# Batch 0's y from rounded high and low parts, the gates in the group norm's load, the row sums later

### What is the reference?

```python
def reference(x, ctx, g_xattn, g_ffn, Wt, Wp, Wg, Wz, gn_w, gn_b, W_base, b_base, W_router, A_stack, B_stack):
    # x, ctx: (8, 256, 1024) float32
    x = x + tanh(g_xattn) * attention(layernorm(x), ctx, ctx, ...)
    x = x + tanh(g_ffn) * ffn(layernorm(x), ...)
    return x

def attention(q, k, v, Wt, Wp, Wg, Wz, gn_w, gn_b):
    t, p, g = Wt @ v, Wp @ q, Wg @ k                      # per batch, 256 x 1024
    att = sum over a group of 32 channels of p * g        # one number per group
    y = blockdiag(Wz) @ (att * t)
    return groupnorm(y, 8 groups) * gn_w + gn_b + v       # v is ctx

def ffn(h, ...):                                          # 8 experts of rank 16, top 2
    return h @ W_base.T + b_base + 2 * lora(h, top2(softmax(h @ W_router.T)))
```

### What was edited?

- Batch 0's y is made from split operands: ScalarE rounds M and both halves of ctx to high parts, VectorE makes the low parts of M and of the first half, GpSimd that of the second half. TensorE then runs six groups of four passes (`y_part`), in the order in which the parts are made, and the row sums' product (`ctx_rows`) stands behind the fourth group.
- The product that forms M stands one quarter of the scores earlier. ScalarE makes the row sums behind the high parts, both scalings of the scores next, then the four copies of y, then the tanh of the gates.
- The gates have no broadcast load of their own; the host places them beside the group norm's columns, and one later load brings both.
- The low parts of ctx lie where batch 1's ctx is loaded, so that load waits for batch 0's y.

```diff
             def load_ctx(b, t):
                 if not is_batch(b, 1):
                     sp.wait_ge(y_done, count(PAIRS, b, 0))
+                if is_batch(b, 1):
+                    sp.wait_ge(y_done, PAIRS)
...
-            sp.dma_start(gates[:, :], g_both.partition_broadcast(P)).then_inc(small_loaded, 16)
...
-            sp.dma_start(gn_wb[:, :, :], gn_cols).then_inc(gn_loaded, 16)
+            sp.dma_start(small[:, :], small_cols).then_inc(small_loaded, 16)
...
# GpSimd
             pool.wait_ge(consts_ready, 1)
+            pool.wait_ge(first_hi_ready, T)
+            nc.gpsimd.tensor_tensor(cs[1][:, 1, :], ctx_of(0, 1), cs[0][:, 1, :].bitcast(F32),
+                                    ALU.subtract).then_inc(first_lo_ready[1], 1)
             rstd_x(0)
...
-            pool.wait_ge(wm_hi, 1)
-            nc.gpsimd.tensor_tensor(w_m[1][:, :, :], w_m_full[:, :, :], w_m[0][:, :, :].bitcast(F32),
-                                    ALU.subtract).then_inc(wm_ready, 1)
...
# ScalarE
                 .then_inc(wm_copied, 1)
+            act.wait_ge(wm_copied, 1)
+            nc.scalar.activation(w_m[0][:, :, :], w_m_full[:, :, :], ACT.Copy).then_inc(wm_hi, 1)
+            for t in range(T):
+                wait_ctx(act, 0, t)
+                nc.scalar.activation(cs[0][:, t, :], ctx_of(0, t), ACT.Copy).then_inc(first_hi_ready, 1)
             act.wait_ge(ident_ready, 1)
             for t in range(T):
                 ctx_sum(0, t, fin[:, :])
                 ctx_column(0, t)
+            for t in range(T):
+                scale_s(0, t)
+            for n in range(PAIRS):
+                y_copy(0, n)
             act.wait_ge(small_loaded, 16)
             nc.scalar.activation(tg[:, :], gates[:, :], ACT.Tanh).then_inc(tanh_done, 1)
-            y_copy(0, 0)
             act.wait_ge(tanh_done, 1)
             act.wait_ge(c_sum_ready, T)
             nc.scalar.activation(fin[:, :], ctx_of(0, 1), ACT.Copy, scale=tg[:, 0:1]).then_inc(ctx_scaled, 1)
-            scale_s(0, 0)
-            y_copy(0, 1)
-            scale_s(0, 1)
-            y_copy(0, 2)
-            y_copy(0, 3)
-            act.wait_ge(wm_copied, 1)
-            nc.scalar.activation(w_m[0][:, :, :], w_m_full[:, :, :], ACT.Copy).then_inc(wm_hi, 1)
...
# VectorE
+            dve.wait_ge(wm_hi, 1)
+            nc.vector.tensor_tensor(w_m[1][:, :, :], w_m_full[:, :, :], w_m[0][:, :, :].bitcast(F32),
+                                    ALU.subtract).then_inc(wm_ready, 1)
+            dve.wait_ge(first_hi_ready, 1)
+            nc.vector.tensor_tensor(cs[1][:, 0, :], ctx_of(0, 0), cs[0][:, 0, :].bitcast(F32),
+                                    ALU.subtract).then_inc(first_lo_ready[0], 1)
             for t in range(T):
                 x_stat(0, t)
...
# TensorE
+            def y_part(k, a, c):
+                pe.wait_ge(first_hi_ready, k + 1)
+                for n in range(PAIRS):
+                    m, h = n // HALVES, n % HALVES
+                    last = nc.tensor.matmul(y_bank[n][:, :], w_m[a][:, k, m * P:(m + 1) * P],
+                                            cs[c][:, k, h * NF:(h + 1) * NF],
+                                            start=(k, a, c) == (0, 0, 0), stop=(k, a, c) == (T - 1, 0, 1))
+                    if (k, a, c) == (T - 1, 0, 1):
+                        last.then_inc(y_done, 1)
...
-                if q == QUARTERS - 2:
+                if q == QUARTERS - 3:
                     pe.wait_ge(wt_loaded, 16)
...
-            pe.wait_ge(wm_copied, 1)
-            for t in range(T):
-                wait_ctx(pe, 0, t)
-            early_y(0, 0)
-            early_y(0, 1)
+            pe.wait_ge(wm_hi, 1)
+            y_part(0, 0, 0)
+            pe.wait_ge(wm_ready, 1)
+            y_part(0, 1, 0)
+            pe.wait_ge(first_lo_ready[0], 1)
+            y_part(0, 0, 1)
+            y_part(1, 0, 0)
             ctx_rows(0)
-            early_y(0, 2)
-            early_y(0, 3)
+            y_part(1, 1, 0)
+            pe.wait_ge(first_lo_ready[1], 1)
+            y_part(1, 0, 1)
             pe.wait_ge(wp_loaded, 16)
             early_weighted(0)
```

More of the change, by code:

```diff
@@ L32, with gated_block_kernel @@
 WARM = 9
-def gated_block_kernel(nc, x, ctx, x_cols, ctx_cols, g_both, wt, wp_t, wg, wz_t, gn_cols,
+def gated_block_kernel(nc, x, ctx, x_cols, ctx_cols, wt, wp_t, wg, wz_t, small_cols,
                        w_ext_t, b_base, b_stack_t, out):
@@ L137, in gated_block_kernel @@
         minus_half = sb("minus_half", [P, T])
-        gates = sb("gates", [P, 2])
+        small = sb("small", [P, 2 * T + 2])
+        gn_wb = small[:, 0:2 * T].rearrange("p (w t) -> p w t", w=2)
+        gates = small[:, 2 * T:2 * T + 2]
         tg = sb("tg", [P, 2])
-        gn_wb = sb("gn_wb", [P, 2, T])
         gn_tg = sb("gn_tg", [P, 2, T])
@@ L187, in gated_block_kernel @@
         small_loaded = sem("small_loaded")
-        gn_loaded = sem("gn_loaded")
         wz_cleared = sem("wz_cleared")
@@ L229, in gated_block_kernel @@
         c_lo_ready = sem("c_lo_ready")
+        first_hi_ready = sem("first_hi_ready")
+        first_lo_ready = [sem(f"first_lo{t}_ready") for t in range(T)]
         c_sum_ready = sem("c_sum_ready")
@@ L1059, in _ @@
             dve.wait_ge(tanh_done, 1)
-            dve.wait_ge(gn_loaded, 16)
+            dve.wait_ge(small_loaded, 16)
             nc.vector.tensor_scalar(gn_tg[:, :, :], gn_wb[:, :, :], tg[:, 0:1], None, ALU.mult)\
@@ L1546 @@
     columns = [np.asarray(a).reshape(a.shape[0], a.shape[1], 4, -1, P).transpose(0, 2, 4, 3, 1) for a in (x, ctx_4096)]
+    gn_cols = np.stack([L0_xattn_gn_w, L0_xattn_gn_b]).reshape(2, -1, P).transpose(2, 0, 1)
+    gates = np.concatenate([g_xattn, g_ffn])
     arrays = {
-        "x": x, "ctx": ctx_4096, "x_cols": columns[0], "ctx_cols": columns[1], "g_both": np.concatenate([g_xattn, g_ffn]),
+        "x": x, "ctx": ctx_4096, "x_cols": columns[0], "ctx_cols": columns[1],
         "wt": L0_xattn_Wt, "wp_t": np.asarray(L0_xattn_Wp).T, "wg": L0_xattn_Wg,
         "wz_t": np.asarray(L0_xattn_Wz).reshape(groups, cg, cg).transpose(0, 2, 1),
-        "gn_cols": np.stack([L0_xattn_gn_w, L0_xattn_gn_b]).reshape(2, -1, P).transpose(2, 0, 1),
+        "small_cols": np.concatenate([gn_cols.reshape(P, -1), np.broadcast_to(gates, (P, 2))], axis=1),
         "w_ext_t": w_rows.T, "b_base": L0_ffn_b_base,
```

### Where does the old version spend its time?

The page is one execution under the profiler, slowest core; times in us unless marked ns, Lnnn a source line. Parts: engine busy times, 40 slices in busy tenths (PEclk is TensorE's granted clock), DMA queues, the critical chain, the costliest instruction groups (busy, mean ns, idle before and its releaser), DMA issues.

```text
span 366.6 us, 6245 instructions
## 1 busy us (share of the span) xinstructions
PE 360.8 (98%) x2146; PEld 342.7 (93%) x2146; DVE 238.0 (65%) x715; ACT 169.2 (46%) x278; POOL 178.9 (49%) x116
## 2 busy tenths in 40 slices
PE   8999999998999999999999999999999999999996
PEld 8675989996999999998999999999999999999996
DVE  1388978997797646957489465894569755553401
ACT  1649885624943473425734457244654341044030
POOL 0047999159518841385506835079331880032410
PEclk9999999999999999999999999999999999999999
DMA  7999923217231660318304081133703110001103
GB/s 270 351 385 385 388 94 139 92 58 288 115 114 60 182 221 1 116 57 276 125 13 158 32 294 74 57 114 116 277 7 114 58 60 0 2 17 41 59 0 114
DMA packets 20866, 48.80 MB, mean 133 GB/s; under 512 B 2160, under 2 KB 6384, under 8 KB 20848
## 3 DMA queue, kind: packets, MB, share of 16 engines
q1 hardware_dynamic: 20528, 48.54, 37.1%
q10 hardware_dynamic: 320, 0.03, 0.1%
HBM read 40.18 MB, written 8.39 MB: 132 GB/s over the span
## 4 chain that ended last, share of the span: by engine, by line
PE 76%; DVE 8%; POOL 5%; SPq 4%; DMA 4%; ACT 1%; issue 1%; DVEq 0%
PE bank L1209 58%; PE bank L1219 8%; PE bank L1325 5%; POOL w_ext_lo L511 5%; DMA w_ext_raw<-in_w_ext_t 4%; PE bank L1295 3%; DVE x_stats L827 1%; DVE xt_lo L978 1%; DVE x L958 1%; DVE x_w L848 1%; DVE cs_lo L870 1%; DVE x_stats L964 1%; DVE cd_lo L864 1%; DVE xd_lo L854 1%; PE bank L1265 1%
## 5 line engine op out<-in xcount | busy, mean ns | idle before, releaser
L1209 PE MATMUL bank<-w_ext_hi,xt_hi 128*128 128x384 f32 (+1 forms) x384 | 131.3, 342 | 0.0
L1209 PE MATMUL bank<-w_ext_lo,xt_hi 128*128 128x384 f32 (+1 forms) x384 | 129.2, 336 | 0.0
L1209 PE MATMUL bank<-w_ext_hi,xt_lo 128*128 128x384 f32 (+1 forms) x384 | 129.2, 336 | 0.0
L1209 PEld LDWEIGHTS bank<-w_ext_hi,xt_hi 128*128 128x128 f32 x384 | 72.2, 188 | 0.4
L1209 PEld LDWEIGHTS bank<-w_ext_hi,xt_lo 128*128 128x128 f32 x384 | 72.2, 188 | 0.3
L1209 PEld LDWEIGHTS bank<-w_ext_lo,xt_hi 128*128 128x128 f32 x384 | 72.1, 188 | 0.0
L505 POOL TENSOR_TENSOR fin<-fin,resid 128x1024 f32<-128x1024 f32 x15 | 35.9, 2393 | 26.0 <-ACT fin L665 19.7
L665 ACT ACTIVATE fin<-bank,fin_shift,fin_scale 128x384 f32<-128x384 f32 (+1 forms) x45 | 25.3, 631 | 41.1 <-PE bank L1325 31.8
L482 POOL TENSOR_TENSOR cd_lo<-cd_raw,cd_hi 128x1024 fp32r<-128x1024 f32 x10 | 23.8, 2399 | 26.6 <-ACT cd_hi L604 26.6
L634 ACT ACTIVATE y<-x,x_neg_mean 128x1024 f32<-128x1024 f32 x16 | 18.5, 1156 | 33.0 <-DVE x_var L971 32.9
L499 POOL TENSOR_TENSOR resid<-x,tf_bias 128x1024 f32<-128x1024 f32 x14 | 33.3, 2401 | 0.5
(11 more groups left out here) (146 smaller groups left out, 695.0 us busy)
## 6 DMA issues: line engine op xcount, KB each, us to landing
out<-fin SPq DMA_DIRECT2D x15, 512.0 KB, 2.7
cd_raw<-in_ctx_cols SPq DMA_DIRECT2D x14, 512.0 KB, 7.1
xd_raw<-in_x_cols SPq DMA_DIRECT2D x14, 512.0 KB, 8.0
cs_raw<-in_ctx SPq DMA_DIRECT2D x14, 512.0 KB, 4.3
x_w<-in_x SPq DMA_DIRECT2D x14, 512.0 KB, 3.3
w_ext_raw<-in_w_ext_t SPq DMA_DIRECT2D x4, 768.0 KB, 13.6
w_ext_raw<-in_w_ext_t SPq DMA_DIRECT2D x2, 784.0 KB, 12.5
cd_first<-in_ctx_cols SPq DMA_DIRECT2D x4, 256.0 KB, 4.5
```

The source lines that it names most:

```text
L1209: last = nc.tensor.matmul(dst, w_at(weights[a], k), m_at(moving[c], k), start=(k == 0 and (a, c) == PARTS[0]), stop=(k == steps - 1 and (a ...
```

### How fast was the old version?

| what | value |
|---|---|
| median of 3 runs | 368.84 us (368.44 to 370.49) |
| the profiled execution, its own time | 368.41 us |
| its span | 366.6 us |
| TensorE matmul busy | 360.8 us (98%) |
| VectorE, ScalarE, GpSimd busy | 238.0, 169.2, 178.9 us |
| TensorE in 0 to 13.2 us, 13.2 to 20.6, 20.6 to 33.7 | 12.00 of 13.20 us, 7.40 of 7.40, 12.88 of 13.10 |
| chain that ended last, by engine | PE 76%, DVE 8%, POOL 5%, SPq 4%, DMA 4% |
| granted TensorE clock | 1.00 in every stretch |

### Faster or slower?

The kernel needs nearly the same time, 0.24% less.

The changed kernel takes 367.87 us (367.33 to 368.31, 13 runs) and the kernel before, in runs beside it, 368.52 us (367.83 to 370.53). The ratio is 0.9976, 95% interval [0.9965, 0.9988]: 0.4 to 1.3 us of 368.5 faster, the medians 0.65 us apart.

What follows compares the result with a forecast made beforehand. TensorE, busy 98% of the span, and at the start the chains feeding it were taken as the bound. 0.2 us from the split y plus 0.6 x 1.1 us from the stall, about 0.9 us, gave 367.9 us, range 366.7 to 369.4.

Steps and rivals of the forecast that it cites:

- The price of the passes: Batch 0's y on TensorE: 24 passes at 0.235 us, about 5.6 us, replace 7.2 us of float32; 1.6 us saved.
- The splits stayed behind the passes: Batch 0's y: the splits fit behind TensorE's passes; the earlier weight product gives ScalarE 1.8 us more.
- TensorE saves 1.4 us and then waits about 1 us, 0.2 us left: At batch 0's weighted product, with x landing as before, TensorE waits for centred scores due at 20.4 us; 0.2 us left.
- The stall of the stream: Early gates load: two 1.5 us slices at 282 and 205 GB/s, not about 390, cost 1.1 us of lost stream.
- x and all loads come earlier, and so do the norm, the low parts and the transposes: If the tiny broadcast causes the stall, all these come up to 1.1 us earlier, including the transposes at 33.74 us.
- the transposes' wait of 0.27 us: TensorE's wait at the transposes at 33.74 us, which the forecast called only 0.27 us.
- the full stall counted for 0.6 of its size: Stall term in the sum: 0.6 x 1.1 us, given somewhat better than even odds.
- The rival: GpSimd's 2.4 us low part and ScalarE's extra passes delay scores and y's copies 2 us: 370.9 us; slower given 0.06.

### Why was the prediction nearly right, and where its steps missed?

**The main cause.** The kernel gained 0.65 us between medians (367.87 and 368.52; ratio 0.9976) because two things that come together in the prologue were shortened together: TensorE's own work, by the split y, and the load stream, by the end of its stall. They meet twice.

- At batch 0's weighted product: before, y kept TensorE until 20.55 us, and the centred scores, which hang on x's landing, were complete at 20.40. After the change the scores are complete at 19.55, and the product starts at 19.70.
- At the transposes of the new x: before, TensorE came there at 33.47 us and waited 0.27 us for ScalarE, which first had to round FFN weights that landed at 31.12 us. After the change TensorE comes at 32.59 us, the weights land at 30.6 us, and the transposes start at 33.24 instead of 33.74 us.

With the split y alone (the one-address load put back) the ratio was 0.9996 [0.9983, 1.0008]: TensorE waited 1.08 us for the scores and then 0.56 us at the transposes for the weights, which landed at 31.3 us. With the stall alone removed from the kernel before it was 0.9993 [0.9981, 1.0004]: the scores waited for the float32 y, and at the transposes ScalarE was ready before TensorE. With both it was 0.9976, and again 0.9975 [0.9965, 0.9984] when the stall was removed in another way, by reading the 1 KB of the gates from 128 separate rows; that kernel took 367.79 us, and with one address in place of the 128 rows 368.49 us in the same series. That the two parts are worth more together than the sum of each alone is what the waits in the traces say; the intervals of the times don't exclude a plain sum.

**The price of the passes: right for one pass, too good for y as a whole.** The forecast was 24 passes at 0.235 us in place of 7.2 us, 1.6 us saved and y done near 19.2 us. The passes start 0.23 us apart and took 5.89 us together; the float32 y took 6.90 us, as 7.2 us adds durations that overlap. So 1.0 us was saved; y starts 0.24 us later than the float32 y did and is done at 19.74. The splits stayed behind the passes, as forecast. The Trainium skill, in "FP8 and Floating Point Precision", section TensorE Precision Notes, counts four passes for true float32; the trace agrees with a ratio near that: 6.90 us for eight float32 products is 0.86 us each, against 0.23 us for one pass.

**"TensorE saves 1.4 us and then waits about 1 us, 0.2 us left": the wait was right, the rest was not there.** With the load stall kept, y and the row sums took 6.3 us instead of 7.3 (13.27 to 19.57, before 13.21 to 20.55), the wait was 1.08 us and the product started at 20.65 us. So 1.0 us was saved and nothing was left.

**The stall of the stream: right.** It was put at 1.1 us with a chance of 0.6. Without it x landed 0.92 us earlier in the profiled run. Its cause is now shown: the same 1 KB at the same place, read from one row per partition, leaves 413 and 407 GB/s where the one-address load leaves 317 and 211. In the kernel before the same replacement left one slice at 339, so it takes away most of the stall and perhaps not always all.

**"x and all loads come earlier, and so do the norm, the low parts and the transposes": this step failed, twice.** First, the 1.1 us were added as if the stall's removal brought them by itself; alone it brought nothing measurable, as the float32 y then binds. Second, the norm's scale did move by 0.84 us, but the transposes by only 0.50 us. ScalarE had to round a half of the FFN weights, which landed at 30.6 us, before it centred the new x; with only these two instructions exchanged the transposes came 0.81 us earlier still and the kernel took 367.42 us. The forecast took the transposes' wait of 0.27 us for small and did not ask what stood ahead of the centring on ScalarE. The size of this loss changes from execution to execution: in that with the 128 separate rows, and ScalarE's order as in the change, the weights were there 0.6 us sooner and the transposes started at 32.89 us without a wait.

**Not seen at all:** the kernels with the split y have two instructions more in VectorE's program, and two idle times of VectorE change with that. Near 28 us, ahead of the sum that makes the new x, 0.40 us of the kernel before are gone, so that this sum starts 1.21 us earlier. Near 78 us VectorE sits idle for 0.46 us in every kernel with the split y, where the others go on after 0.11 us. This takes most of what is left in the profiled execution: 0.47 us earlier before it, 0.12 us after it. And it is not made up for: in all eight kernels the profiled execution ends 290.3 to 290.5 us after the start of that instruction, by its own time. Both changes appeared as well in the kernel before with two idle memsets more on VectorE, so they hang on the place of the later instructions in that program. Which mechanism makes them was not settled.

So the forecast of 367.9 us lies on the median, but not by its sum, and in part by luck. It took 0.9 us from 368.84; beside each other the kernel before has 368.52, and the medians are 0.65 us apart. And the full stall counted for 0.6 of its size stood in for a larger gain upstream that two later waits cut down. The rival, a slower kernel because GpSimd's low part and ScalarE's passes delay the scores and y's copies by 2 us, did not come: the scores were 0.85 us earlier.

### What carries over to other kernels?

Where two paths meet at one instruction within a few tenths of a microsecond (here 20.40 and 20.55 us, then 33.47 and 33.74 us), price them together: shortening either alone can look worthless, and a trial of one part can lead to dropping a good change. Then follow the gain to the next meeting point on every engine, as an in-order queue that waits for a load ahead of the urgent work swallows it. A tiny load that is a broadcast of one address is worth replicating in memory where it stands ahead of loads that are on the path.

### What was not expected of the hardware?

- A load of 1 KB took about 1 us from the stream when its 128 rows had one address (an estimate from the slices of 282 and 205 GB/s beside some 390), and little or nothing when each row had its own (413 and 407 GB/s in the changed kernel; one slice of 339 in the kernel before). The Trainium skill, in "DMA: Bandwidth & Descriptors", section Bandwidth, calls transfers under 64 KB descriptor-dominated; here the two loads had the same size and the same number of rows, and only one brought the deep dip, so size alone did not decide.
- Two needless one-column memsets early in VectorE's program brought an idle time of 0.46 us near 78 us, over 70 us later, in place of 0.11, and took away one of 0.40 us near 28 us. The Trainium skill, in "Runtime: NRT & Kernel Launch", section Instruction fetch mechanics, says that each engine fetches its program in blocks and that crossing a block is mostly hidden. That the idle time is such a crossing was not tried, and no run here shows it: the trace after has one 8 KB transfer of instructions near it, between 78.5 and 78.8 us, behind the idle time and not in it.
- One elementwise instruction on VectorE took 1.28 us alone and 2.11 us beside a GpSimd instruction, with the same shape.
